# Last unit of a superblock: the second block of sums ahead of the last two key pieces, the transpose of the sums ahead of the last two maxima

### Which function is being tuned?

```python
xn = _layernorm(x, axis=-1)                       # x: (2, 4096, 256) f32
x = x + _L0_attn_ref(xn, W_qkv, b_qkv) + _L0_ffn_ref(xn, ...)

def _L0_attn_ref(x, W_qkv, b_qkv):                # 16 heads of p = 16
    qkv = (x @ W_qkv + b_qkv).reshape(B, D, 3, H, p).transpose(2, 0, 3, 1, 4)
    q, k, v = (qkv[0], qkv[1], qkv[2])
    scores = jax.nn.softmax(jnp.einsum('bhip,bhjp->bhij', q, k), axis=-1)
    out = jnp.einsum('bhij,bhjp->bhip', scores, v)
    return out.reshape(B, D, N)
```

### What was edited?

In the 16th unit of each superblock TensorE does `sums(u, 1)` after `score(u + 1, 7)` and before pieces 6 and 7, where it came after them. VectorE does `turn(s)` in the same turn of its loop before the maxima of pieces 6 and 7, where it came after them. In the other fifteen units the order stays.

```diff
                     for j in range(PIECES):
+                        if s >= 0 and u == QT - 1 and j == PIECES - 2:
+                            turn(s)
                         if n < PAIRED:
...
-                    if s >= 0 and u == QT - 1:
-                        turn(s)
...
                     score(u + 1, 6)
                     score(u + 1, 7)
+                    if u % UNITS == UNITS - 1:
+                        sums(u, 1)
                     piece(n, 6)
                     piece(n, 7)
-                    sums(u, 1)
+                    if u % UNITS != UNITS - 1:
+                        sums(u, 1)
```

### What does the profiler show before the change?

How to read it: one execution, slowest core, us unless ns; L and a number is a source line. 1 busy time by engine, 2 the same in 40 slices (tenths; PEclk the granted TensorE clock), 3 DMA queues, 4 the chain that set the end, 5 groups by cost and what they waited for, 6 DMA issues and landing times.

```text
span 5352.4 us, 98874 instructions
## 1 busy us (share of the span) xinstructions
PE 5283.0 (99%) x36138; PEld 2263.1 (42%) x36138; DVE 4807.0 (90%) x9106; ACT 4954.8 (93%) x9745; POOL 1570.8 (29%) x677
## 2 busy tenths in 40 slices
PE   7899999999999999999999999999999999999999
PEld 6533333333333333333333333333333333333798
DVE  6799999999999999999999999999999999997333
ACT  5699999999999999999999999999999999999544
POOL 2568886222212222112222122221222221221000
PEclk9899999999999999999999999999999999999999
DMA  6501111000000000000000000000000000000111
GB/s 212 172 27 37 44 52 36 10 13 13 13 11 6 13 13 13 13 11 11 13 13 13 11 6 13 13 13 13 10 13 13 13 13 10 7 13 10 36 47 35
DMA packets 212355, 140.01 MB, mean 26 GB/s; under 512 B 149288, under 2 KB 189096, under 8 KB 209320
## 3 DMA queue, kind: packets, MB, share of 16 engines
q1 hardware_dynamic: 208432, 110.90, 8.1%
q0 software_dynamic: 3456, 23.07, 1.2%
HBM read 88.75 MB, written 42.99 MB: 25 GB/s over the span
## 4 chain that ended last, share of the span: by engine, by line
PE 40%; ACT 37%; DVE 11%; issue 8%; DVEq 0%; ACTq 0%
ACT probs L884 31%; PE psum L1174 14%; PE psum L1136 12%; DVE maxima L957 7%; PE psum L1160 7%; ACT spill L900 6%; PE psum L1277 3%; PE psum L1262 3%; DVE merged L953 2%; PE psum L1115 1%; DVE o_t L1001 1%; DVE neg_parts L982 0%; DVE neg_parts L986 0%; DVE neg_max L973 0%; DVE maxima L953 0%
## 5 line engine op out<-in xcount | busy, mean ns | idle before, releaser
L884 ACT ACTIVATE probs<-psum 128x512 f32<-128x512 f32 x8192 | 4272.8, 630 | 93.0 <-PE psum L1160 62.0
L957 DVE TENSOR_REDUCE maxima<-psum 128x1 f32<-128x512 f32 x6042 | 3870.7, 684 | 164.4 <-PE psum L1136 130.2
L1160 PE MATMUL psum<-q_rows,k_rows 50*128 50x512 f32 x8192 | 2338.2, 482 | 0.0
L1136 PE MATMUL psum<-k_halves,q_halves 48*128 48x512 f16 x7049 | 2198.3, 386 | 14.5 <-DVE maxima L957 4.9
L1174 PE MATMUL psum<-probs,v_cols 128*17 128x512 f32 x16384 | 2163.2, 600 | 3.8
L1160 PEld LDWEIGHTS psum<-q_rows,k_rows 50*128 50x128 f32 x8192 | 1300.2, 187 | 155.8 <-ACT probs L884 82.5
L1136 PEld LDWEIGHTS psum<-k_halves,q_halves 48*128 48x128 f16 x7049 | 528.9, 93 | 1404.4 <-DVE maxima L953 824.3
L785 POOL TENSOR_TENSOR o_t<-o_t,recip 128x256 f32<-128x256 f32 x64 | 39.6, 619 | 3211.7 <-DVE recip L1005 3211.7
L708 POOL TENSOR_SCALAR q_rows<-q_halves,unscales 48x2048 fp32r<-48x2048 f16 x128 | 695.9, 5437 | 12.1
L953 DVE CUSTOM_DVE_ANT_0 merged<-psum,spill 128x512 bf16<-128x512 f32 x1007 | 689.9, 685 | 9.4 <-PE psum L1136 7.1
L900 ACT ACTIVATE spill<-psum 128x512 f32<-128x512 f32 x1007 | 631.9, 628 | 13.6 <-PE psum L1136 8.0
(11 more groups left out here) (131 smaller groups left out, 2379.9 us busy)
## 6 DMA issues: line engine op xcount, KB each, us to landing
q_halves<-q_parts SPq DMA_DIRECT2D x384, 64.0 KB, 2.3
k_halves<-k_parts SPq DMA_DIRECT2D x192, 64.0 KB, 2.3
planes<-in_up_planes POOLq DMA_DIRECT2D x10, 1024.0 KB, 5.0
planes<-in_down_planes POOLq DMA_DIRECT2D x10, 1024.0 KB, 5.0
y<-in_x SPq DMA_DIRECT2D x16, 512.0 KB, 4.3
xn_transposed<-xnt SPq DMA_DIRECT2D x16, 512.0 KB, 5.1
q_parts<-parts SPq DMA_DIRECT2D x32, 256.0 KB, 5.6
k_parts<-parts SPq DMA_DIRECT2D x32, 256.0 KB, 2.7
```

The source lines that it names most:

```text
L884: nc.scalar.activation(probs[:, 2 * (u % 2) + half, BANK * g:BANK * g + BANK], ps_s[:, r % 4, :], ACT.Exp).then_inc(s_exp, 1)
L957: nc.vector.tensor_reduce(largest, region(use), axis=AX_X, op=ALU.max).then_inc(s_region_free, 1)
L1136: nc.tensor.matmul(region(use_of[n, j]), q_halves[lower:lower + ROWS, m % 2, P * t:P * t + P], keys[lower:lower + ROWS, :], start=True, st ...
L1160: nc.tensor.matmul(ps_s[:, r % 4, :], k_rows[s // 2 % 2][lower:lower + ROWS + MAX_PARTS, key:key + P], q_rows[s % 2][lower:lower + ROWS + ...
```

### How long did it take before?

| | |
|---|---|
| median of three runs | 5352.67 us |
| profiled execution | 5354.18 us, span 5352.4 us, mean granted clock 0.994 |
| TensorE matmul busy | 5283.0 us (99%) |
| ScalarE busy | 4954.8 us (93%) |
| VectorE busy | 4807.0 us (90%) |
| transposes of the sums (L1001) | 64 of 705 ns |

### What did the forecast say?

VectorE was taken to set the pace at a superblock's end; 0.35 us of new idleness at 63 boundaries is 22 us, of which 20 us passed on gives 5373 us, with a range of 5346 to 5394 us.

### Faster or slower?

Change in run time: +0.81%.

The change makes the kernel slower: 5394.0 us (median of six runs, 5392.0 to 5397.0) against 5350.4 us for the kernel before in its six (5349.49 to 5354.24), a ratio of 1.0081 with a 95% interval of [1.0069, 1.0092]. That is 43.6 us, or 0.69 us at each of 63 boundaries between superblocks. The prediction had 20 us, and the measured time lies on the upper edge of its range. The mean granted clock is 0.994 in both profiled executions, so it takes no part in the difference.

The account below looks back on a forecast made before the run.

Parts of the forecast that it names:

- Pace at the superblock's end: At a superblock's end VectorE runs without a gap; late, it holds back pieces, scores and ScalarE, idle 93.0 us before exponentials.
- The size of the gap: Before the transpose VectorE waits 0.3 to 0.45 us; priced at 0.35 us, 22 us over 63 boundaries, 20 us passed on.
- The second term: VectorE's work at the superblock's end: the change removes none, only moves a transpose of about 0.63 us ahead of two maxima.
- The gap belongs to the sums, not to the transpose: At the moved transpose, VectorE is free at about 2557.31 and waits for sums ending at about 2557.6 to 2557.75.
- The other side: TensorE's 0.37 us wait at the next sums goes, giving back up to 20 us, about 5335 us; chance of faster 0.18.

### Why the prediction had the direction right and the size too small

**The main cause.** VectorE paces the kernel at a superblock's end, and the change takes its work away for a moment. For each tile of queries TensorE makes eight key pieces, and VectorE takes the maxima of seven of them. TensorE's block of sums, moved ahead of key pieces 6 and 7, stands between piece 5 and everything that VectorE can do next: the transpose needs those sums, and pieces 6 and 7 come behind them. The transposes waited 67.0 us instead of 30.0 us, on the average 0.60 us at each of 62 boundaries where they had not waited before, and the kernel went from 5350.4 to 5394.0 us. With a transpose that reads something already there and pieces 6 and 7 put back ahead of the sums, the kernel took 5350.97 us, as before; with the same transpose and the sums still ahead it took 5380.5 us.

**Pace at the superblock's end: right, but the gapless run holds at every other boundary only.** The prediction said that VectorE runs there without a gap. At 31 boundaries it did; at the 31 between it already waited about 0.21 us for piece 6 in the kernel before, 6.6 us in all. The prediction also said that a late VectorE holds back pieces through the three PSUM banks, then scores, then ScalarE. The trace after shows every link at one boundary: 0.46 us of idle time before the transpose, 0.87 us before TensorE's next piece 1, 0.56 and 0.33 us on ScalarE. Over the span ScalarE's idle time before its exponentials and its rectifying grew by 36.7 us, from 106.6 to 143.3 us. The wait of 0.87 us is put down to a ScalarE exponential in the profile; the weight load of that same piece names VectorE's merged maximum, whose bank it needs, as its last releaser.

**The size of the gap: the step that failed.** The prediction priced VectorE's new wait at 0.35 us, 22 us over all boundaries, and took 20 us of that as passed on. It took the middle of 0.3 to 0.45 us. In the one kind of superblock that it read, the sums start 0.42 us behind the last score (2575.08 and 2575.50 in the trace after), and the wait is 0.46 us, just above that span. In every other one the last score itself waits for ScalarE (0.23 us at its weight load), the sums come later, and the wait is about 0.75 us. The mean is 0.60 us, 37.0 us in all, of which 6.6 us replace the older waits for piece 6; 30.4 us, 0.49 us at a boundary, are new idle time. The second term is VectorE's busy time, which the prediction left at nothing because no work is removed: it rose by 8.1 us (4807.0 to 4815.1 us). Its idle time ahead of the maxima of piece 6, the merged ones, fell by 7.2 us (9.4 to 2.2 us), nearly all of it the older waits. With 0.7 us more ahead of the other maxima (164.4 to 165.1 us), 37.0 + 8.1 - 7.2 + 0.7 is 38.6 us, of 39.4 us by which the profiled span grew. This is an account of where the time appeared, and why the busy time rose was not tested. So the wait was undersized and a term was missing. The span grew by more than the new idle time, so none of that was hidden behind other work. That the measured time still lies inside the range, at its very end, is owed to the range's width.

**The gap belongs to the sums, not to the transpose: half said.** The prediction spoke of VectorE waiting for the sums in order to transpose. With the transpose put back behind the two maxima and only the sums moved up, the kernel took 5409.92 us, more than with the whole change: VectorE then waited for piece 6, 61.7 us against 7.1 us before. The transpose's move is what softens the change, since VectorE can begin it when the sums end and pieces 6 and 7 are made meanwhile. Alone it costs still more: with only the transpose moved the kernel took 5415.95 us, as the transpose then waits for sums that stand behind two pieces.

**The other side: it did not come.** The prediction's case for a faster kernel was that TensorE's wait for the transpose at the next sums would be given back, up to 20 us. That wait did go, from 23.4 to 0.2 us, and the kernel became slower. With a transpose that waits for no sums and TensorE's old order it was gone as well, and the kernel took 5350.97 us, as before; whether a small gain and a small cost of the transpose's early place cancel there was not separated. (The other side's 5335 us is also a slip: 20 us off 5352.67 us is 5332.67 us.)

**TensorE's order.** The moved sums held the pieces back for as long as they ran. The Trainium skill's page "PSUM — Partial Sum Buffer", section "Engine vs sequencer instructions", says that matrix products start and complete in program order. This case's trace agrees: the pieces behind the moved sums start at 2576.49, 0.99 us after the sums started, and VectorE has been idle since 2576.16.

### What carries over to other kernels?

Before moving a block of work up on an in-order engine, ask what its consumer will be doing while that block runs: here a block of 1.05 us was put where the consumer, after piece 5, had no filled bank left. A wait that one engine shows (23.4 us on TensorE) is worth removing only if that engine sets the pace there; taking it from TensorE put 37.0 us of waiting on VectorE's transposes. Read a repeated boundary in more than one instance, as kinds of boundary can alternate: 0.46 and 0.75 us here, where the prediction had looked at one. And take off what stood there before: at the second kind 0.21 us of the wait was old.

### What did the runs show that was not expected?

The two halves of the change cost 58.5 and 64.5 us alone and 43.6 us together, so each half is partly the remedy of the other. And ScalarE, which was idle for only 93.0 us before its 8192 exponentials in the kernel before, enters the price at a boundary through TensorE: where one score waits 0.23 us for a free score bank, VectorE waits about 0.75 us, elsewhere 0.46 us. That wait of the score was there before the change as well (0.21 us), and cost VectorE about 0.21 us then.
